# The order of the first tiles on every engine, and the last output tile in two column halves

## What was changed

In stage F the product of tile 0 no longer stands behind the turn of tile 1: that turn moves to the middle of the product. ScalarE makes three signs before it copies tile 0's high part, and normalizes tile 1 after that. Tile 2 is loaded after the fourth block of the FFN weight, its statistics are taken before tile 1's low half, and GpSimd handles its variance earlier. The turns of tiles 2, 3 and 4 are made after the fifth k of the product before them, and TensorE's loop begins with tile 4. The last output tile is made as two products of 24 matmuls, one for each half of the columns, each with its own VectorE step and its own store.

```diff
--- before.py
+++ after.py
@@ -388,6 +388,10 @@
                           v_scr[b * QT:(b + 1) * QT, :, g * GH * DH:(g + 1) * GH * DH]
                           .rearrange("t p c -> p t c")).then_inc(v_ld[n % 2], 16)
 
+        def out_parts(t):
+
+            return [(0, DM)] if t < NT - 1 else [(0, HALF), (HALF, DM)]
+
         block = ctx.enter_context(nc.Block())
 
 
@@ -415,7 +419,7 @@
             load_x(1, 1, 0)
             for j in range(KT):
                 sp.dma_start(wf[:, j, :], wffn_t[j * P:(j + 1) * P, :]).then_inc(wf_ld[j], 16)
-                if j == KT - 3:
+                if j == KT // 2 - 1:
                     load_x(2, 0, 1)
             load_x(3, 1, 1)
             for t in range(2):
@@ -491,8 +495,9 @@
                 sp.dma_start(xres[p], x[t * P:(t + 1) * P, :]).then_inc(base_ld[p], 16)
 
             def store_out(t, p):
-                sp.wait_ge(c_out, t + 1)
-                sp.dma_start(out[t * P:(t + 1) * P, :], outc[p]).then_inc(out_st[p], 16)
+                for i, (at, end) in enumerate(out_parts(t)):
+                    sp.wait_ge(c_out, t + 1 + i)
+                    sp.dma_start(out[t * P:(t + 1) * P, at:end], outc[p][:, at:end]).then_inc(out_st[p], 16)
 
 
             for t in range(2):
@@ -547,7 +552,7 @@
             for t in range(NT - 2, NT):
                 store_out(t, t % 2)
             for p in range(2):
-                sp.wait_ge(out_st[p], 16 * (NT // 2))
+                sp.wait_ge(out_st[p], 16 * (NT // 2 + p))
 
 
         @block.gpsimd
@@ -592,10 +597,12 @@
             pool.sem_inc(abs_done, 1)
             pool.wait_ge(sign_done, 2)
             magnitude(1)
+            f_step(2, 0)
             sum_up(1)
             pool.wait_ge(sign_done, KT)
             for i in range(1, NT // 2 - 1):
-                f_step(i * 2, 0)
+                if i > 1:
+                    f_step(i * 2, 0)
                 magnitude(i + 1)
                 f_step(i * 2 + 1, 1)
                 sum_up(i + 1)
@@ -721,15 +728,14 @@
 
             act.wait_ge(ones_set, 1)
             nc.scalar.activation(table, ones[:, 0:1], ACT.Sign)
-            for t in range(2):
-                normalize_x(t, t, 0)
+            normalize_x(0, 0, 0)
             for j in range(KT):
                 act.wait_ge(wf_ld[j], 16)
                 nc.scalar.activation(wsl[F][:, j, 0, :], wf[:, j, :], ACT.Sign).then_inc(sign_done, 1)
-                if j == 1:
+                if j == 2:
                     xt_high(0, 0)
-                if j == 4:
-                    xt_high(1, 1)
+                    normalize_x(1, 1, 0)
+            xt_high(1, 1)
             normalize_x(2, 0, 1)
             for t in range(2):
                 split_hi(Q, t, t, 0)
@@ -909,17 +915,17 @@
             for t in range(2):
                 dve.wait_ge(x_ld[t], 16)
                 statistics(t, t, lambda: None)
-            for t in range(2):
-                x_low(t, t)
+            x_low(0, 0)
             xt_low(0, 0)
-            xt_low(1, 1)
             dve.wait_ge(x_ld[0], 32)
             statistics(2, 0, lambda: None)
+            x_low(1, 1)
+            xt_low(1, 1)
             dve.wait_ge(x_ld[1], 32)
             statistics(3, 1, lambda: None)
+            x_low(2, 0)
             for t in range(2):
                 split_lo(Q, t, t, 0)
-            x_low(2, 0)
             f_out(0, 0, 0)
             xt_low(2, 0)
             with dve.Fori(1, NT // 2 - 1) as j:
@@ -1046,11 +1052,12 @@
                         recips(n, 0)
 
             def c_out_step(t, p):
-                dve.wait_ge(c_done, t + 1)
                 dve.wait_ge(resid_done, t + 1)
                 need(dve, out_st[p], 16 * (t // 2))
-                nc.vector.scalar_tensor_tensor(outc[p], banks(4 + 2 * p, 2), 1.0 / (SX * SW), basec[p],
-                                               ALU.mult, ALU.add).then_inc(c_out, 1)
+                for i, (at, end) in enumerate(out_parts(t)):
+                    dve.wait_ge(c_done, t + 1 + i)
+                    nc.vector.scalar_tensor_tensor(outc[p][:, at:end], banks(4 + 2 * p, 2)[:, at:end], 1.0 / (SX * SW),
+                                                   basec[p][:, at:end], ALU.mult, ALU.add).then_inc(c_out, 1)
 
             c_out_step(0, 0)
             recips(GROUPS - 1, 1)
@@ -1075,13 +1082,13 @@
                                                   part[:, k * P:(k + 1) * P], idh)
                 ins.then_inc(xt_done, 1)
 
-            def product(dst, lhs, wparts, passes, between=None):
+            def product(dst, lhs, wparts, passes, between=None, cols=(0, 1)):
 
 
                 order = [(a, b) for a in range(2) for b in range(2) if (a, b) in passes]
                 for k in range(KT):
                     for a, b in order:
-                        for c in range(2):
+                        for c in cols:
                             ins = nc.tensor.matmul(dst[c], lhs(k, a),
                                                    wparts[:, k, b, c * HALF:(c + 1) * HALF],
                                                    start=(k == 0 and (a, b) == order[0]),
@@ -1113,16 +1120,23 @@
                 pe.wait_ge(xtl_out, ready(t))
                 block_product(F, t, p, between)
 
-            for t in range(2):
-                turn_x(t, t)
+            def signs_or_turn(k):
+
+                if k == 3:
+                    turn_x(1, 1)
+                pe.wait_ge(sign_done, k + 2)
+
+            turn_x(0, 0)
             pe.wait_ge(sign_done, 1)
-            f_product(0, 0, lambda k: pe.wait_ge(sign_done, k + 2))
-            f_product(1, 1, lambda k: turn_x(2, 0) if k == KT - 2 else None)
-            f_product(2, 0, lambda k: turn_x(3, 1) if k == KT - 3 else None)
-            with pe.Fori(1, NT // 2 - 1) as j:
-                for t, p in ((j * 2 + 1, 1), (j * 2 + 2, 0)):
+            f_product(0, 0, signs_or_turn)
+            for t in range(1, 4):
+                f_product(t, t % 2, lambda k: turn_x(t + 1, (t + 1) % 2) if k == 4 else None)
+            with pe.Fori(2, NT // 2 - 1) as j:
+                for t, p in ((j * 2, 0), (j * 2 + 1, 1)):
                     turn_x(t + 1, 1 - p)
                     f_product(t, p)
+            turn_x(NT - 1, 1)
+            f_product(NT - 2, 0)
             pe.wait_ge(ones_set, 1)
             pe.wait_ge(asum_done, KT)
             for c in range(2):
@@ -1279,9 +1293,10 @@
                 i, b = t % QT, t // QT
                 if i == 0:
                     pe.wait_ge(ol_done, 2 * NG * (b + 1))
-                product([ps[:, 4 + 2 * (t % 2) + c, :] for c in range(2)],
-                        lambda k, a: ot[b * NG + k][:, a, i * P:(i + 1) * P],
-                        wo, THREE).then_inc(c_done, 1)
+                dst = [ps[:, 4 + 2 * (t % 2) + c, :] for c in range(2)]
+                for cols in ([0, 1],) if t < NT - 1 else ([0], [1]):
+                    product(dst, lambda k, a: ot[b * NG + k][:, a, i * P:(i + 1) * P], wo, THREE,
+                            cols=cols).then_inc(c_done, 1)
 
             pe.wait_ge(nat_out, use(GROUPS, 0) + 1 + RB)
             out_product(0)
```

## The computation

```python
x = hidden_states                     # (2, 1024, 1024), float32
xn = layernorm(x)
qkv = clip(xn @ Wqkv.T, -8, 8)        # 3072 columns
q, k = layernorm(q) * w + b, ...      # 32 heads of 32
probs = softmax(causal(q @ k.T * 32**-0.5 + alibi))
attn = (probs @ v) @ Wout.T
W = mean(abs(Wffn), axis=1) * sign(Wffn)
out = x + attn + (xn @ W.T + bias)
```

## The kernel as it stood

| | before |
|---|---|
| time, median of 3 runs | 1314.6 us |
| time of the profiled execution | 1314.75 us |
| its span | 1312.7 us |
| TensorE busy | 1286.6 us (98%) |
| share of TensorE in the chain of waits | 96% |
| end of turn 3, start of turn 4 (chain) | 40.37 us, 44.77 us |
| start of turn 5 (timeline) | 54.20 us |
| 32 matmuls of L1085 from 55.26 us (chain) | 6.91 us |
| 16 transposes of L1074 from 54.36 us (chain) | 0.89 us |
| one copy L708 on ScalarE | 1.00 us |
| low half of a tile, L893 on VectorE | 1.23 us |

### One profiled run, no edit

How to read it: one execution, slowest core, us unless ns; L and a number is a source line. 1 busy time by engine, 2 the same in 40 slices (tenths; PEclk the granted TensorE clock), 3 DMA queues, 4 the chain that set the end, 5 groups by cost and what they waited for, 6 DMA issues and landing times.

```text
span 1312.7 us, 35664 instructions
## 1 busy us (share of the span) xinstructions
PE 1286.6 (98%) x14628; PEld 634.2 (48%) x14628; DVE 806.7 (61%) x1811; ACT 509.6 (39%) x1018; POOL 574.4 (44%) x360
## 2 busy tenths in 40 slices
PE   5999999999999999999999999999999999999998
PEld 3455444444444444444355555555555555444443
DVE  4665378788777772114688888888888887011111
ACT  6544011111111110000067777778777777600000
POOL 5553000000000000000047777777777777797664
PEclk9999999999999999999999999999999999999999
DMA  6555122222222227922123334444433331344443
GB/s 241 173 173 204 66 58 80 76 74 74 76 77 78 78 81 161 219 72 72 41 55 88 88 91 90 99 98 97 103 91 86 87 91 37 115 153 145 144 147 126
DMA packets 167718, 137.97 MB, mean 105 GB/s; under 512 B 116273, under 2 KB 132785, under 8 KB 167346
## 3 DMA queue, kind: packets, MB, share of 16 engines
q1 hardware_dynamic: 68020, 99.55, 25.1%
q10 hardware_dynamic: 99566, 36.50, 12.3%
HBM read 93.42 MB, written 42.21 MB: 103 GB/s over the span
## 4 chain that ended last, share of the span: by engine, by line
PE 96%; DVE 1%; DMA 1%; ACT 1%; POOL 1%; issue 0%; SPq 0%; DVEq 0%; ACTq 0%; POOLq 0%
PE ps L1085 59%; PE ps L1155 10%; PE ps L1210 10%; PE ps L1233 9%; PE ps L1239 3%; PE ps L1213 2%; PE ps L1074 1%; PE ps L1243 1%; PE ps L1252 1%; DMA arena<-in_x 0%; POOL arena L651 0%; DMA arena<-arena 0%; ACT arena L793 0%; PE ps L1162 0%; DVE ps L988 0%
## 5 line engine op out<-in xcount | busy, mean ns | idle before, releaser
L1085 PE MATMUL ps<-arena 128*128 128x512 f16 x3584 | 784.2, 380 | 0.3 <-ACT arena L708 0.3
L1085 PEld LDWEIGHTS ps<-arena 128*128 128x128 f16 (+1 forms) x3584 | 348.4, 98 | 423.4 <-issue 12.3
L793 ACT ACTIVATE arena<-ps 128x512 f32<-128x512 f32 (+3 forms) x768 | 332.5, 499 | 121.2 <-PE ps L1213 68.6
L988 DVE CUSTOM_DVE_ANT_0 ps<-ps,arena 128x128 f32<-128x128 f32 (+3 forms) x512 | 238.7, 519 | 37.6 <-PE ps L1155 37.2
L1210 PE MATMUL ps<-arena 128*32 128x512 f16 (+3 forms) x3072 | 254.4, 327 | 3.4 <-DVE arena L940 1.4
L1155 PE MATMUL ps<-arena 127*32 127x512 f16 (+3 forms) x3072 | 235.4, 328 | 0.2
L641 POOL TENSOR_TENSOR arena<-arena 128x2048 f32<-128x2048 f32 (+1 forms) x48 | 202.6, 4220 | 37.4 <-ACT arena L793 35.0
L651 POOL TENSOR_TENSOR arena<-arena 128x1536 f32<-128x1536 f32 (+1 forms) x32 | 93.8, 2932 | 254.8 <-PE ps L1233 182.9
L992 DVE TENSOR_REDUCE arena<-ps 128x1 f16<-128x512 f32 x256 | 166.8, 689 | 47.4 <-PE ps L1155 47.4
L564 POOL TENSOR_TENSOR small<-small 128x1 f32<-128x1 f32 x48 | 19.5, 406 | 382.8 <-DVE small L876 381.1
L1233 PE MATMUL ps<-arena 128*32 128x512 f32 (+3 forms) x1536 | 159.6, 486 | 0.5 <-issue 0.3
(11 more groups left out here) (55 smaller groups left out, 843.6 us busy)
## 6 DMA issues: line engine op xcount, KB each, us to landing
arena<-in_x SPq DMA_DIRECT2D x32, 512.0 KB, 5.2
arena<-in_wqkv_t SPq DMA_DIRECT2D x48, 256.0 KB, 6.1
base_scr<-arena SPq DMA_DIRECT2D x16, 512.0 KB, 3.0
v_scr<-arena SPq DMA_DIRECT2D x16, 512.0 KB, 2.9
arena<-r_scr SPq DMA_DIRECT2D x32, 256.0 KB
arena<-base_scr SPq DMA_DIRECT2D x16, 512.0 KB, 4.2
out_dram<-arena SPq DMA_DIRECT2D x16, 512.0 KB, 6.1
arena<-v_scr ACTq DMA_DIRECT2D x14, 512.0 KB, 4.2
```

What stands on the lines that cost most here:

```text
L793: nc.scalar.activation(slot(c)[:, j, :], ps[:, TRB[x % RB], 0:w], ACT.Exp, scale=SCALE).then_inc(exp_done, 1)
L988: ins = nc.vector.tensor_tensor_reduce(tile, tile, mnat[:, HALF - width:HALF], scale=-1.0, scalar=3e38, op0=ALU.add, op1=ALU.min, accum_ou ...
L1085: ins = nc.tensor.matmul(dst[c], lhs(k, a), wparts[:, k, b, c * HALF:(c + 1) * HALF], start=(k == 0 and (a, b) == order[0]), stop=(k == KT ...
```

## Timing with the edit

About level: a run takes 0.32% less time than it did.

The changed kernel took 1310.0 us (median of 9, 1309.02 to 1310.4), the kernel before beside it 1314.53 us (median of 9, 1311.3 to 1317.09). The ratio is 0.9968 with a 95% interval of 0.9958 to 0.9979, so 4.2 us less, between 2.8 and 5.5. The forecast was 1309.5 us, 5.1 us under the 1314.6 us known then.

A forecast was written before the change was run, and what follows sets the result against it. The prediction took TensorE as the bound, busy for 98% of the span. 1314.6 us less 3.9 at the start and 1.2 at the end gave 1309.5 us, 8 times in 10 between 1307.0 and 1312.3.

The forecast's parts named there:

- The new start: Start of stage F: the first product starts at about 14.3 us instead of 17.34, before the second tile is turned.
- about as many slow matmuls again, 2.1 us lost: First product: the first nine or so matmuls ran at half pace; about as many would again, costing 2.1 us.
- The single wait that stays: Ahead of turn 5 (sixth group of transposes): 4.4 us of VectorE work, 2.6 us covered by 12 matmuls, 1.8 us remain.
- The clock at the fifth group of transposes: Turn 4: after 2.69 us idling it ran at half pace (1.87 us), as did some five matmuls; now inside a product.
- its 10.7 us of lost time: TensorE to the start of turn 5: 42.8 us less 32.1 of full-pace work; becomes 6.0, plus 2.0 if pace drops again.
- 3.9 us for the start: First tiles, to the start of turn 5: gain put at 2.7 to 4.7 us, entered in the sum as 3.9.
- passing on the gain: Whole kernel: TensorE time won in the first 55 us, and after its last matmul, should pass to the end unchanged.
- The end: Last output tile: halves hide 0.6 us of VectorE's 1.22 us step and 0.6 of the 2.6 us store, 1.2 us.
- The strongest counter-case: First tile: TensorE stays at half pace, some 20 more slow matmuls give back 4.3 us, about 1313.8 us; within 0.2%: 0.11.

## Review

### Why the forecast of the gain was right, and where its terms were off

**The main cause.** TensorE bounds this kernel, and what it loses in the first 50 us goes to the end. From its first group of transposes to its sixth it has 32.1 us of work at full pace; it took 43.0 us before and 39.0 us after. Two rows of the chain before show the half pace, 60 matmuls that take 12.96 us at full pace and 32 that take 6.91:

```profile
17.34 14.75 PE ps L1085 x60
...
46.63 7.73 PE ps L1085 x32
```

The losses, from timeline and chain (lost time against 0.216 us a matmul and 0.89 us a group of transposes):

| lost on TensorE | before | after |
|---|---|---|
| first group of transposes at half pace | 1.0 us | 1.0 us |
| idle ahead of the first product | 2.2 us | 1.2 us |
| second group of transposes at half pace | 1.0 us | 0 |
| first product's matmuls at half pace | 1.8 us | 2.9 us |
| idle ahead of the third product | 0.25 us | 0 |
| idle ahead of the fifth group (before), sixth (after) | 2.7 us | 1.9 us |
| half pace after that idle time | 1.8 us | 0 |
| sum (0.2 us of before are not placed) | 10.7 us | 7.0 us |

With the order of the first tiles alone, and the last tile whole, the kernel took 1311.03 us beside 1313.55 us; the stores in halves take off the last 1.1 us.

**The new start: right in its place, and worth less than its 2.8 us.** The prediction had the first product, now ahead of the second tile's transposes, at about 14.3 us instead of 17.34; it started at 14.54. Those 2.8 us are spent at half pace, 0.43 us a matmul, so they are worth about half. The term "about as many slow matmuls again, 2.1 us lost" measured 2.9 us in this profile, 2.1 us with the same order and a whole last tile (5.58 us for 16 matmuls), and 2.0 us in both kernels with the new start alone (5.46 and 5.49 us). So the term was right for three executions and 0.8 us short for the fourth. That it is TensorE's own idleness, and not the transfers which fill the first 20 us, is shown by the run with 56 matmuls on constants ahead of the first transposes: 12 matmuls in 2.75 us beside 410 to 422 GB/s, where the change without them has 0.43 us a matmul beside 410 and 412 GB/s, and 1307.79 us. The Trainium skill says the same ("TensorE: Matmul & The Clock Gate", Part 1: The HAM clock gate): the throttled clock is the default and activity releases it, and the number of slow matmuls differs from run to run. The traces agree: 0.43 us a matmul at first, 0.216 us later, and between 2.0 and 2.9 us lost with one and the same start.

**The single wait that stays: right.** The prediction took the 4.4 us between one group of transposes and the next that must wait for VectorE, less 2.6 us of matmuls, as 1.8 us of wait. (It called all 4.4 us VectorE work; by the chain of waits VectorE's instructions are 3.7 us of it.) The wait measured 1.87 us, and the same 1.87 us with only the later turns moved.

**The clock at the fifth group of transposes: right in the trace, but not in every execution.** This is the term that failed. The prediction took the half pace of the fifth group and of the matmuls behind it from one profile and counted it in full among its 10.7 us of lost time; by the rows it is 1.8 us. The granted clock fell there to 0.50 (1.2 GHz) for some 3.4 us after 2.69 us of idling. But of 52 timed executions of the kernel before, 18 read a mean clock of 1.000, which leaves no room for such a fall. 17 read 0.998, which goes with it, and 17 read 0.999, which fits a fall there or one after the last matmul alone. So the fall is in between a third and two thirds of the executions (17 to 34 of 52), and the term is worth 0.6 to 1.2 us, not 1.8. Of the executions with the later transposes inside the products, or with the idle time filled by 20 matmuls on constants, none of 63 reads 0.998 (10 read 0.999).

The times follow this label only in part. In the first set of the kernel before, 13 executions at 0.998 have a median of 1314.82 us and 8 at 1.000 one of 1312.35 us. In the second set 4 at 0.998 and 10 at 1.000 both have 1312.24 us, and the slowest, up to 1317.38 us, read 0.999. So single executions differ by some us for another reason, which stays open, and what the fall is worth comes from the rows and not from these times.

**The sum again.** From first to sixth group: 43.0 less 1.8 is 41.2 us with the clock held, down to 39.0 us (38.2 us with the same order and the last tile whole), so 2.2 to 3.0; 0.6 to 1.2 for the clock; 1.1 at the end; less 0.4 given back later. That makes 3.5 to 4.9 us, where 4.2 us were measured (2.8 to 5.5) and 5.1 forecast. That the profile's own pair shows 4.3 us is in part because its execution of before was one with the fall. Two things about the forecast were not worked out and came well. It took 3.9 us for the start, where its own terms gave 4.7, without saying why; and it started from 1314.6 us, a median of three, where the kernel before had 1313.55 us and 1312.54 us in the two later sets. The same 5.1 us taken from those would be 1308.5 and 1307.4 us.

**The parts do not show up alone.** Moving only the later groups of transposes gave 1312.92 us, only the new start 1312.53 us, beside 1313.55 us, both within their intervals of no change (0.9983 to 1.0004 and 0.9983 to 1.0002); both together gave 1311.03 us. From first to sixth group, with the clock held, the traces have 41.1 us (old order, idle time filled), 41.0 (later groups moved; its first product waited 2.86 us, not 2.22), 39.6 (new start) and 38.2 (both). So the new start is worth 1.5 us and the move of the later groups 1.4 us on top of it, each no larger than the spread of single executions.

**A step not in the sum: passing on the gain.** The prediction let everything won early pass "unchanged". In the profiles 3.8 us were won at the sixth group of transposes and 3.7 us at the end of the products, and 0.4 us went at the hand-over to the attention, where a transfer has to land first: it took 4.58 us after and 4.17 us before, and TensorE's wait for it grew from 0.6 to 1.2 us. Whether the change brings this is not shown: from VectorE's last step of product V until the attention goes on it is 10.0 us before and with the new start alone, and 10.2 to 10.4 us in the other six profiles.

**The end: right.** Two column halves of the last tile were to hide 1.2 us. From the start of VectorE's last step to the end it fell from 4.4 to 3.2 us, and it is 4.4 us again with the last tile whole. The step went from 1.22 to 0.69 us and the store from 2.6 to 2.0 us, together 1.1 us. The Trainium skill ("DMA: Bandwidth & Descriptors", Anatomy of one DMA — SWDGE (gpsimd) path) gives, for a transfer issued by GpSimd, a fixed part of about 2.0 us and bytes over 436 GB/s. By its second part the halved transfer saves an estimated 0.60 us, and the trace agrees (2.6 less 2.0), though these stores are issued by SyncE. The fixed part is smaller for them: 2.0 us less 0.6 is 1.4 us.

**The strongest counter-case** was that TensorE stays at half pace through some 20 more matmuls and gives back 4.3 us. Against the kernel before it did for about five more in one profile (1.1 us) and for about one in each of the three others with the new start and nothing ahead of it.

### What to carry to other kernels

Time won ahead of TensorE's first full-pace stretch is spent on slow matmuls, so here an earlier start was worth about half of what it looks like. Put as much work as there is into the wait, even matmuls on constants: with 56 of them the kernel took 1307.8 us instead of 1310.0 us, and the two sets of executions do not overlap. Move small interruptions inside a product rather than between two. A clock fall after an idle time that one profile shows may be absent in many executions (at least 18 of 52 here): read the mean clock of the timed ones before counting it in full, and ask what else moves that mean. A last tile in two halves hides 0.5 of the last step's 1.2 us and 0.6 of the store's 2.6 us, and costs nothing here, as each matmul loads its weights anyway (3584 loads at that line before and after).

### What the runs showed of the hardware that was not expected

An idle time of 2.7 us ahead of the same instruction let the granted clock fall in some executions of one and the same kernel and not in others: 17 of 52 read a mean of 0.998 and 18 read 1.000, and in another kernel 4 and 2 of 12. With 1.87 us as the longest idle time of the stage behind the start of its first product, none of 39 reads 0.998 and 34 read 1.000. With twenty matmuls in the 2.7 us, none of 24 reads 0.998.

The granted clock reads 1.00 from the start of the span in all profiles, while in those without extra matmuls ahead the matmuls up to about 20 us stand 0.43 us apart: for the first stretch the pace has to be read from the gaps.

The two kernels with the idle time filled lose 1.2 us in the attention, between 875 and 967 us (91.4 us where the others have 90.1 to 90.2), 800 us behind the only lines that differ. The cause is open.
